# Two-layer graph kernel: first batch loaded and split by halves, last projection in the other PSUM banks, and a reordered loop

## The chip, the cores and the metric

The kernel runs on one core of a Trainium2 chip. The metric is device time in microseconds (us) of one execution. TensorE is written PE, its weight loads PEld, VectorE DVE, ScalarE ACT, GpSimd POOL, and SyncE SP; SP issues every DMA here.

## What is computed

16 graphs of 512 nodes and 256 features pass through two layers (`x`, `adj`, `nodemask` and the weights are inputs; the mask is all ones in the data):

```python
h = jnp.maximum(_layernorm(x, axis=-1), 0.0)
x = x + _L0_gnn_ref(h, adj, L0_gnn_kernel)     # relu((adj @ h) @ kernel) * (row of h not all zero)
h = jnp.maximum(_layernorm(x, axis=-1), 0.0)
x = x + _L1_gnn_ref(h, nodemask, adj, adj, L1_gnn_W_qkv, L1_gnn_W_out, L1_gnn_b_out)
# L1: 8 heads of 64; attn = 0.33*softmax(q k^T / 8) + 0.33*adj + 0.33*exp(-adj)
#     out = (attn @ v) @ W_out + b_out
```

## The kernel before

Every engine runs one hand-written instruction stream: `first()` (the front: weights, and batch 0 up to its queries, keys and values), then `body(b, p)` for b = 0 to 14, then `final(15, 1)`. A body does the attention of batch b and, between its pieces, the whole front of batch f = b + 1. The order inside each stream is written out by hand as a list of calls, one list for each engine; nothing schedules at run time. An instruction starts when its engine has finished the one ahead and the semaphores it names have arrived.

Each fp32 operand is split into two fp16 parts, high (HI) and low (LO), and each product is three matmuls: HI·HI, HI·LO, LO·HI (`PRODUCTS`, line 38, and `split_mm`). ACT usually makes the HI part (`hi_...`, `..._high`), DVE or POOL the LO part (`lo_...`, `..._low`).

PSUM is used as follows. `s_ps` holds two halves of 128x1024 for scores and for the products from which row maxima are taken. `f_ps` is two banks of 512 columns, used in turn by 20 products of a batch. `o_ps` is one bank for the attention output and for the projection. `m_ps` is one bank for small transposes.

Steps of a batch that the prediction names, in the order of the data:

- `adj_h1`: adj·h, 24 matmuls of 512 columns. `t_kernel`: times the layer's kernel, 24 of 256 columns. `relu_y`, `add_y`, then the second layer norm (`norm_stats`, `norm_var`, `norm_rstd` on POOL, `norm_bias`, `relu_norm`).
- `h2_transposes`: h turned, 8 transposes. `hi_h2T` (ACT) and `lo_h2T` (DVE) copy it to `hT`. `key_mean`: 8 matmuls of one column into `m_ps`, read by `mask_keys` (DVE), which also writes `hT`.
- `queries_keys` (8 uses of `f_ps`), `values` (4 uses). `hi_pair` and `lo_pair` write them to `slab`. SP moves the slab to the head layout in 12 DMAs for each four heads (`move_high`, `move_low`) and `move_maxima` adds the negated row maxima.
- `maxima_steps`: q·k products for the row maxima; `take_maxima` (DVE) reduces each 128x1024 block. `scores`, `exponentials` (ACT), `p_high`, `p_low` (fp16 parts of the exponentials), `attend` (48 matmuls of 64 or 65 columns for a head), `divide` (DVE), `pair_transposes`, `hi_pair_out`, `lo_pair_out`.
- `u_product`: the (adj + exp(-adj)) part, 24 matmuls of 512 columns. `projection`: 18 matmuls of 256 columns for each of four row tiles, of which 6 use the u part (`wc`) and 12 the heads (`wo`).
- `product_wc`, in the front only: the fused weight W_v·W_out, 16 matmuls of 256 columns in fp32 (two passes of 8).

In the front of before, PE does `adj_h1(0, 0)` only after `adj_lo` and `h_lo` of the whole batch; `product_wc` stands between `key_mean(0)` and `queries_keys(0, 0, Q)`. In the last batch `projection(b, 0)` to `projection(b, 3)` come last, through the single bank of `o_ps`, two tiles at a time, with `add_projection` between.

Of the kernel before, what the change touches and what calls it, by code (L numbers as in the profile page):

```python
# [78 lines left out]
def gnn_kernel(nc, x, adj, nodemask, k0, w_qkv, w_out, b_out, identity, bias_rows, out):  # L79
# [7 lines left out]
    with ExitStack() as ctx:  # L87
# [119 lines left out]
        ln_bias = sem("ln_bias")  # L207
        ln_relu = sem("ln_relu")
# [107 lines left out]
        def _(sp):  # L316
# [5 lines left out]
            def load_adj(f):  # L322

                wait(sp, adj_sum, NT * f)
                wait(sp, adj_lo, 2 * f)
                sp.dma_start(adj_sb[:], adj[f].rearrange("(t p) m -> p t m", p=P)).then_inc(adj_loaded, 16)

            def move_mask_bias(f, p):

                if f == 0:  # L330
                    sp.wait_ge(bias_stored, 16)
# [80 lines left out]
            def first():  # L412
                load_x(0)
                load_adj(0)
                load_k0()
                load_ident()
                load_mask_rows()
                load_out()
                load_qkv()
                load_b()  # L420
                store_mask_bias()
                move_mask_bias(0, 0)
                move_bias(0, 1)
                move_bias(0, 0)
                load_adj(1)
                load_x(1)
                move_high(0, 0)
                move_mask_bias(1, 1)
                move_low(0, 0)
                move_maxima(0, 0, 0)  # L430
                move_high(0, 1)
                move_low(0, 1)

            def body(b, p):
                before, load = after_first(b), has_load(b)
                if before:
                    store(b - 1, 1 - p)
                move_maxima(b, p, 1)
                if load:
                    load_adj(b + 2)  # L440
                move_bias(b + 1, 0)
                move_high(b + 1, 0)
                if load:
                    load_x(b + 2)
# [3 lines left out]
                if load:  # L448
                    move_mask_bias(b + 2, p)
# [3 lines left out]
            def final(b, p):  # L453
                store(b - 1, 1 - p)
                move_maxima(b, p, 1)
# [8 lines left out]
        def _(pe):  # L464
# [17 lines left out]

            def adj_h1(f, ft):

                if ft == 0:
                    pe.wait_ge(adj_lo, 2 * (f + 1))
                    pe.wait_ge(h_lo, 2 * f + 1)
                bank = f_bank(f, F_T + ft)
                split_mm(bank, lambda a, i: h_s[:, a, i, ft * P:(ft + 1) * P],
                         lambda c, i: adjT[:, c, i, :], NT).then_inc(f_full, 1)  # L490
# [158 lines left out]

            def turn_mask():  # L650
# [34 lines left out]
            def first():  # L685
                turn_mask()
                adj_h1(0, 0)
                adj_h1(0, 1)
# [3 lines left out]
                sum_batches()  # L692
                t_kernel(0, 1)
                h2_transposes(0, 0)
# [4 lines left out]
                product_wc()  # L699
                queries_keys(0, 0, Q)  # L700
                queries_keys(0, 0, K)
                queries_keys(0, 1, Q)
                maxima_steps(0, 0, 0, 0)
                queries_keys(0, 1, K)
                values(0, 0)
                maxima_steps(0, 0, 0, 1)
# [3 lines left out]
                values(0, 3)  # L710
                maxima_steps(0, 0, 0, 3)
                queries_keys(0, 2, Q)
                queries_keys(0, 2, K)
                maxima_transpose(0, 0)
                queries_keys(0, 3, Q)
                queries_keys(0, 3, K)

            def body(b, p):
# [9 lines left out]
                if before:  # L728
                    projection(b - 1, 0)
                maxima_steps(b, p, 1, 0)  # L730
                if before:
                    projection(b - 1, 1)
# [13 lines left out]
                scores(b, p, 2, 0)  # L746
                maxima_transpose(b, 1)
                scores(b, p, 2, 1)
                adj_h1(f, 1)
                scores(b, p, 3, 0)  # L750
                attend(b, p, 1, 0)
# [969 lines left out]
```

## Time and profile before

| | us |
|---|---|
| median of 3 runs | 1188.66 (1188.47 to 1189.11) |
| the profiled execution, its own time | 1187.82 |
| span of its instructions | 1186.0 |
| PE busy | 1149.6 (97%) |
| DVE busy | 1026.7 (87%) |
| ACT busy | 860.1 (73%) |
| POOL busy | 543.2 (46%) |

The span is what the trace covers; 1.8 us of the profiled execution lie around it. PE's busy time is a union of modelled, overlapping matmuls, so the distance from one matmul's start to the next one's says more than its duration: 512 columns show a duration of 0.38 us but follow each other every 0.22 us.

### The profile page before, as it was taken

How to read it: one execution, taken by the hardware profiler on the slowest of the kernel's cores; microseconds unless marked ns; L12 is line 12 of the kernel's file. 1: busy time of each engine (PE TensorE's matmuls, PEld its weight loads, DVE VectorE, ACT ScalarE, POOL GpSimd, SP SyncE). 2: the span in 40 equal slices, each digit the busy share in tenths (PEclk: the TensorE clock that was granted, in tenths of full speed). 3: DMA queues.
4: the chain of work that ended last, by engine and by line, in shares of the span. 5: the costliest groups of instructions: out<-in, count | busy, mean ns of one | idle time of the engine just before them, and what ended most of it. 6: DMA issues, size and time to landing. Idle time of an engine off the chain costs nothing.

```text
span 1186.0 us, 28989 instructions
## 1 busy us (share of the span) xinstructions
PE 1149.6 (97%) x11708; PEld 684.8 (58%) x11708; DVE 1026.7 (87%) x1734; ACT 860.1 (73%) x1303; POOL 543.2 (46%) x273
## 2 busy tenths in 40 slices
PE   3889999999999999999999999999999999999997
PEld 2446565656666556565556656556565656656566
DVE  5888888988889888898988889888898988889885
ACT  4479587686968769587685967769587685967753
POOL 1244627264281724627265282734627265272631
PEclk9899999999999999999999999999999999999999
DMA  3422506143060422506143070421505133060220
GB/s 140 117 55 62 123 2 154 31 103 82 3 165 19 112 73 56 129 2 149 36 102 83 1 167 19 112 73 51 134 2 147 37 95 90 2 165 20 54 72 20
DMA packets 85892, 90.70 MB, mean 76 GB/s; under 512 B 8576, under 2 KB 77312, under 8 KB 85760
## 3 DMA queue, kind: packets, MB, share of 16 engines
q1 hardware_dynamic: 85760, 88.86, 30.2%
q8 instruction: 93, 1.52, 0.6%
q14 instruction: 39, 0.32, 0.1%
HBM read 29.96 MB, written 8.40 MB: 32 GB/s over the span
## 4 chain that ended last, share of the span: by engine, by line
PE 68%; DVE 23%; issue 4%; ACT 3%; POOL 1%; DMA 1%; ACTq 0%; SPq 0%; DVEq 0%
PE f_ps L469 30%; PE o_ps L469 11%; DVE p_s L1295 9%; PE s_ps L571 5%; PE s_ps L593 4%; PE s_ps L595 4%; PE o_ps L614 4%; PE o_ps L618 4%; PE o_ps L616 3%; DVE p_s L1291 2%; ACT p_s L964 2%; PE m_ps L628 2%; DVE stats L1177 2%; DVE hT L1211 1%; POOL rstd L1618 1%
## 5 line engine op out<-in xcount | busy, mean ns | idle before, releaser
L1645 POOL TENSOR_TENSOR p_s<-p_f,p_s 128x1024 f16<-128x1024 f32 x126 | 274.6, 2196 | 453.2 <-DVE p_s L1291 240.4
L1285 DVE TENSOR_REDUCE maxima<-s_ps 128x2 f32<-128x1024 f32 x256 | 304.8, 1218 | 20.9 <-PE s_ps L571 20.9
L955 ACT ACTIVATE p_f<-s_ps 128x1024 f32<-128x1024 f32 x256 | 255.1, 1017 | 14.1 <-PE s_ps L595 14.1
L964 ACT ACTIVATE p_s<-p_f 128x1024 f16<-128x1024 f32 x204 | 208.2, 1050 | 7.9 <-PE o_ps L618 5.0
L614 PE MATMUL o_ps<-vh,p_s 128*128 128x65 f16 x2048 | 200.9, 194 | 0.6 <-DVE o_pair L1314 0.6
L618 PE MATMUL o_ps<-vh,p_s 128*128 128x65 f16 x2048 | 200.9, 193 | 0.0
L616 PE MATMUL o_ps<-vl,p_s 128*128 128x64 f16 x2048 | 200.7, 192 | 0.0
L614 PEld LDWEIGHTS o_ps<-vh,p_s 128*128 128x128 f16 x2048 | 186.7, 98 | 18.2 <-DVE o_pair L1314 1.3
L616 PEld LDWEIGHTS o_ps<-vl,p_s 128*128 128x128 f16 x2048 | 185.6, 98 | 16.8
L593 PE MATMUL s_ps<-qa,ka 128*128 128x512 f16 x512 | 194.3, 379 | 0.7 <-issue 0.6
L595 PE MATMUL s_ps<-qb,km 66*128 66x512 f16 x512 | 194.5, 380 | 0.0
L618 PEld LDWEIGHTS o_ps<-vh,p_s 128*128 128x128 f16 x2048 | 185.5, 97 | 0.0
L469 PE MATMUL f_ps<-hT,wqkv 128*128 128x512 f16 x768 | 181.5, 379 | 1.8 <-DVE slab L1212 0.6
L1295 DVE TENSOR_TENSOR p_s<-p_f,p_s 128x1024 f16<-128x1024 f32 x130 | 154.3, 1218 | 1.5
L879 ACT ACTIVATE slab<-f_ps 128x512 f16<-128x512 f32 x128 | 77.4, 605 | 86.5 <-PE f_ps L469 86.3
L1212 DVE SCALAR_TENSOR_TENSOR slab<-f_ps,slab 128x512 f16<-128x512 f32 x128 | 87.6, 685 | 50.6 <-ACT slab L879 48.8
L469 PEld LDWEIGHTS f_ps<-hT,wqkv 128*128 128x128 f16 x768 | 70.9, 97 | 95.4 <-issue 16.6
L1622 POOL TENSOR_TENSOR h_s<-h_f,h_s 128x1024 f16<-128x1024 f32 x32 | 68.3, 2133 | 92.3 <-ACT h_s L971 87.6
L879 ACT ACTIVATE uT<-f_ps 128x512 f16<-128x512 f32 x32 | 19.1, 596 | 109.9 <-PE o_ps L469 69.9
L469 PE MATMUL f_ps<-adjT,h_s 128*128 128x512 f16 x384 | 90.1, 385 | 5.5 <-POOL h_s L1622 5.5
L469 PE MATMUL o_ps<-wo,oT 128*128 128x256 f16 x768 | 94.5, 273 | 0.5 <-DVE oT L1320 0.5
L469 PE MATMUL f_ps<-wqkv,hT 128*128 128x512 f16 x384 | 91.2, 380 | 0.7 <-DVE slab L1212 0.4
(104 smaller groups left out, 1894.0 us busy)
## 6 DMA issues: line engine op xcount, KB each, us to landing
adj_sb<-in_adj SPq DMA_DIRECT2D x16, 1024.0 KB, 5.9
qa<-slab SPq DMA_DIRECT2D x128, 128.0 KB
ka<-slab SPq DMA_DIRECT2D x128, 128.0 KB
xin<-in_x SPq DMA_DIRECT2D x16, 512.0 KB, 6.9
km<-slab SPq DMA_DIRECT2D x64, 128.0 KB
qb<-slab SPq DMA_DIRECT2D x64, 128.0 KB
out<-x SPq DMA_DIRECT2D x15, 512.0 KB, 3.0
mask_all<-mask_bias_rows SPq DMA_DIRECT2D x16, 128.0 KB, 3.1
```

The lines of the kernel that those rows point to most:

```text
L469: last = nc.tensor.matmul(dst, lhs(a, i), rhs(c, i), start=open_group and n == 0, stop=close_group and n == len(steps) - 1)
L593: nc.tensor.matmul(s_ps[:, half, k, :], ka[:, h, cols], qa[:, h, :], start=True, stop=False)
L595: last = nc.tensor.matmul(s_ps[:, half, k, :], km[0:DH + 2, h, cols], qb[0:DH + 2, h, :], start=False, stop=True)
L614: nc.tensor.matmul(dst, hi, vh[:, p, jt, h, 0:DH + 1], start=jt == 0 and it == 0, stop=False, skip_group_check=True)
L616: nc.tensor.matmul(dst[:, 0:DH], hi, vl[:, p, jt, h, :], start=False, stop=False, skip_group_check=True)
L618: last = nc.tensor.matmul(dst, lo, vh[:, p, jt, h, 0:DH + 1], start=False, stop=jt == NT - 1, skip_group_check=True)
L879: nc.scalar.activation(dst, f_ps[:, i % 2, :], ACT.Copy, scale=scale, **more).then_inc(f_hi, 1)
L955: nc.scalar.activation(p_f[:, h % 2, half, :].rearrange("p (k n) -> p k n", k=2), s_ps[:, half], ACT.Exp, scale=DH ** -0.5).then_inc(s_fre ...
L964: nc.scalar.activation(p_s[:, h % 2, half, HI, :], p_f[:, h % 2, half, :], ACT.Copy).then_inc(p_hi[half][h % 2], 1)
L1285: nc.vector.reduce_max(maxima[:, h:h + 2, it], s_ps[:, j % 2], AX_X).then_inc(s_free[j % 2], 1)
L1295: nc.vector.tensor_tensor(p_s[:, h % 2, half, LO, :], p_f[:, h % 2, half, :], p_s[:, h % 2, half, HI, :], ALU.subtract).then_inc(p_lo[half ...
L1645: nc.gpsimd.tensor_tensor(p_s[:, h % 2, half, LO, :], p_f[:, h % 2, half, :], p_s[:, h % 2, half, HI, :], ALU.subtract).then_inc(p_lo[half ...
```

## The change

1. **First batch by halves.** x and adj of batch 0 are loaded as two DMAs each (`load_x0`, `load_adj0`), the layer norm runs over half the rows at a time (`half_norm_var`, `half_norm_rstd`, `half_norm_bias`), and the fp16 parts are made by halves on DVE and ACT (`adj0_high`, `h0_high`, `adj0_low`, `h0_low`), none on POOL. The second layer norm of batch 0 is by halves too.
2. **adj·h product by product.** `adj_h1` does HI·HI of all tiles, then HI·LO, then LO·HI (`adj_product`), so the low parts are waited for later.
3. **Front order.** The load of the layer's kernel goes ahead of adj; `product_wc` goes ahead of `h2_transposes`; weights' splits are spread differently.
4. **Loop order.** Calls change places on all five streams. Of the 16 `p_high` of a pass ACT now makes 14 and DVE 2 (13 and 3 before); of the 16 `p_low` DVE makes 6 and POOL 10 (8 and 8 before); `h_low(f, 0)` goes from POOL to DVE. On SP `load_x` and `load_adj` are issued ahead of the slab moves.
5. **Last projection in `f_ps`.** `project_last` does it in ten parts of 6 or 12 matmuls with both banks of `f_ps`; `u_product(15, 1)` is earlier.

The core of the diff:

```diff
+            def adj_product(f, ft, n):
+
+                a, c = PRODUCTS[n]
+                if f and ft == 0:
+                    if n == 0:
+                        pe.wait_ge(h_hi, 2 * f + 1)
+                        pe.wait_ge(adj_hi, 2 * f)
+                    elif n == 1:
+                        pe.wait_ge(adj_lo, 2 * f)
+                    else:
+                        pe.wait_ge(h_lo, 2 * f + 1)
+                bank = f_bank(f, F_T + ft) if n == 0 else f_ps[:, (F_T + ft) % 2, :]
+                for i in range(NT):
...
+            def project_last(b, half, part):
+
+                dst = f_ps[:, half, :].rearrange("p (k n) -> p k n", k=2)
+                if part == 0:
+                    both_evacuated(b, F_U + 1)
+                    pe.wait_ge(f_free[half], f_count(b, F_U + half))
+                else:
+                    pe.wait_ge(m_free, m_pair(b, part - 1) + 1)
...
 # the front's DVE stream
-                norm_var(0, 0)
-                norm_bias(0, 0)
+                half_norm_var(0, 1)
+                half_norm_bias(0, 0)
+                half_norm_bias(0, 1)
                 cast_mask()
-                adj_low(0, 0)
-                adj_low(0, 1)
-                h_high(0, 0)
+                adj0_high(0)
+                rows_used(0)
+                h0_high(0)
+                adj0_low(0)
+                sum_mask()
+                adj0_low(1)
+                h0_low(0)
...
 # SP's stream in a body
+                if load:
+                    move_mask_bias(b + 2, p)
                 move_maxima(b, p, 1)
                 if load:
+                    load_x(b + 2)
                     load_adj(b + 2)
                 move_bias(b + 1, 0)
                 move_high(b + 1, 0)
```

**PE, the front up to the first queries** (`s_ps<-ident,x` is the turning of W_v, `o_ps<-p_f,uT` is `product_wc`, `m_ps<-ident,o_pair` the mask's turn). Before:

```order
L653 MATMUL m_ps<-ident,o_pair 128x64
L469 MATMUL f_ps<-adjT,h_s 128x512 x24
L662 MATMUL s_ps<-mask_cols,ones 128x64
L670 MATMUL s_ps<-ident,x 128x128 x8
L469 MATMUL f_ps<-wk,hT 128x256 x12
L657 MATMUL o_ps<-row_sum,same_batch 64x1
L469 MATMUL f_ps<-wk,hT 128x256 x12
L511 MATMUL f_ps<-ident,h_f 128x128 x8
L526 MATMUL m_ps<-mean_cols,h_s 128x1 x8
L681 MATMUL o_ps<-p_f,uT 128x256 x8
L469 MATMUL f_ps<-hT,wqkv 128x512 x18
```

After:

```order
L527 MATMUL f_ps<-adjT,h_s 128x512 x4
L719 MATMUL m_ps<-ident,o_pair 128x64
L723 MATMUL o_ps<-row_sum,same_batch 64x1
L527 MATMUL f_ps<-adjT,h_s 128x512 x20
L728 MATMUL s_ps<-mask_cols,ones 128x64
L736 MATMUL s_ps<-ident,x 128x128 x8
L492 MATMUL f_ps<-wk,hT 128x256 x24
L747 MATMUL o_ps<-p_f,uT 128x256 x8
L555 MATMUL f_ps<-ident,h_f 128x128 x8
L570 MATMUL m_ps<-mean_cols,h_s 128x1 x8
L492 MATMUL f_ps<-hT,wqkv 128x512 x12
```

The first four products of adj·h now stand ahead of the mask's turn, and `product_wc` has moved from behind `key_mean` to ahead of the transposes of h.

**PE, a pass of the loop, around `key_mean`** (`m_ps<-mean_cols,h_s`; `s_ps` rows are scores, `o_ps` rows attention). Before:

```order
L511 MATMUL f_ps<-ident,h_f 128x128 x8
L593 MATMUL s_ps<-qa,ka 128x512
L595 MATMUL s_ps<-qb,km 128x512
L593 MATMUL s_ps<-qa,ka 128x512
L595 MATMUL s_ps<-qb,km 128x512
L526 MATMUL m_ps<-mean_cols,h_s 128x1 x8
L614 MATMUL o_ps<-vh,p_s 128x65
```

After:

```order
L662 MATMUL o_ps<-vh,p_s 128x65
L570 MATMUL m_ps<-mean_cols,h_s 128x1 x8
L637 MATMUL s_ps<-qa,ka 128x512
L639 MATMUL s_ps<-qb,km 128x512
L637 MATMUL s_ps<-qa,ka 128x512
L639 MATMUL s_ps<-qb,km 128x512
L637 MATMUL s_ps<-qa,ka 128x512
L639 MATMUL s_ps<-qb,km 128x512
L637 MATMUL s_ps<-qa,ka 128x512
L639 MATMUL s_ps<-qb,km 128x512
L492 MATMUL f_ps<-hT,wqkv 128x512 x6
```

Between the transposes and `key_mean` stood one half of scores; now both halves of an `attend` and one of scores stand there, and two halves of scores follow it ahead of the first queries.

**ACT, the same place** (`hT,f_sum` is `hi_h2T`, `p_f` an exponential, `p_s` a `p_high`, `gT` is `g_high`, `slab` is `hi_pair`). Before:

```order
L871 ACTIVATE h_f<-x,nbias,rstd 128x256 x4
L955 ACTIVATE p_f<-s_ps 128x1024
L879 ACTIVATE hT,f_sum<-f_ps 128x512 x2
L955 ACTIVATE p_f<-s_ps 128x1024
L964 ACTIVATE p_s<-p_f 128x1024 x2
L978 ACTIVATE gT<-e_sb 128x1024
L879 ACTIVATE slab<-f_ps 128x512
```

After:

```order
L949 ACTIVATE h_f<-x,nbias,rstd 128x256 x4
L1045 ACTIVATE p_f<-s_ps 128x1024 x2
L957 ACTIVATE hT,f_sum<-f_ps 128x512 x2
L1045 ACTIVATE p_f<-s_ps 128x1024
L1054 ACTIVATE p_s<-p_f 128x1024 x3
L957 ACTIVATE slab<-f_ps 128x512
```

Beside the two `hi_h2T`, five 128x1024 operations stood between the layer norm's relu and the first `hi_pair`; six stand there now.

## Rows read from the trace of the kernel before

**Rows 1.** Stretch, length; busy PE, PEld, DVE, ACT, POOL; PE clock, DMA share, GB/s.

```profile
0.00:14.95 14.95, 0.33 (x1) 0.21 (x2) 7.78 (x21) 6.75 (x14) 5.14 (x7) 1.00 0.76 277
...
64.66:135.56 70.90, 69.06 (x696) 39.48 (x695) 61.10 (x108) 55.35 (x86) 35.41 (x18) 0.98 0.34 79
135.56:1130.89 995.33, 991.56 (x10190) 591.17 (x10188) 879.49 (x1473) 745.76 (x1128) 476.70 (x236) 1.00 0.31 75
1130.89:1171.42 40.53, 39.67 (x559) 27.50 (x556) 36.01 (x54) 24.59 (x30) 13.61 (x6) 1.00 0.15 38
1171.42:1186.00 14.58, 9.02 (x76) 7.22 (x76) 3.43 (x7) 0.97 (x2) 0.00 (x0) 1.00 0.11 36
```

**Rows 2.** Chain that ended last, front: start us, us, what.

```profile
1.23 6.29 DMA adj_sb<-in_adj
...
9.55 2.34 ACT h_f L871 x8
...
14.95 7.34 PE f_ps L469 x24
...
31.89 2.17 PE f_ps L511 x8
...
34.47 4.43 PE o_ps L681 x16
38.90 2.60 PE f_ps L469 x12
```

**Rows 3.** Timeline of the front: start, duration, engine, [idle before].

```profile
4.79 1.41 DVE L1177 BATCH_NORM_STATS2 stats<-xin 128x6 f32<-128x256 f32 x4 [1.41 <-DMA xin<-in_x]
...
8.94 2.35 DVE L1217 TENSOR_TENSOR adjT<-adj_sb,adjT 128x1024 f16<-128x1024 f32 x2
...
57.55 0.57 SPq L377 DMA_DIRECT2D qb<-m_row  x1
...
60.94 1.29 DVE L1212 SCALAR_TENSOR_TENSOR slab<-f_ps,slab 128x512 f16<-128x512 f32 x2 [2.23 <-ACT slab L879]
...
64.66 2.76 PE L469 MATMUL f_ps<-gT,h_s 128*128 128x512 f16 x12
```

**Rows 4.** PE's busy time and granted clock in two short stretches.

```profile
32.00:36.00 4.00, 3.96 (x20) 0.50 0.14 38
...
70.70:74.00 3.30, 3.30 (x11) 0.55 0.00 0
```

**Rows 5.** Timeline of one pass around `key_mean`, in order of start.

```profile
527.10 1.06 PE L511 MATMUL f_ps<-ident,h_f 128*128 128x128 f32 x8
...
528.81 0.38 PE L595 MATMUL s_ps<-qb,km 66*128 66x512 f16 x1
529.28 0.35 PE L526 MATMUL m_ps<-mean_cols,h_s 128*128 128x1 f16 x8
...
530.56 1.22 DVE L1253 CAST_PREDICATED hT<-mask_all,m_ps 128x1024 f16<-128x1024 uint16 x1
...
532.04 1.46 PE L469 MATMUL f_ps<-hT,wqkv 128*128 128x512 f16 x6
...
533.61 0.60 ACT L879 ACTIVATE slab<-f_ps 128x512 f16<-128x512 f32 x1 [0.29 <-PE f_ps L469]
```

**Rows 6.** ACT's `p_high` in the page's costliest groups: busy, mean ns.

```profile
L964 ACT ACTIVATE p_s<-p_f 128x1024 f16<-128x1024 f32 x204 | 208.2, 1050 | 7.9 <-PE o_ps L618 5.0
```

**Rows 7.** Chain that ended last, from the last attention output on.

```profile
1171.44 0.17 DVE row_sums L1303
...
1172.33 0.67 PE m_ps L628 x4
...
1174.40 3.46 PE o_ps L469 x30
...
1178.63 4.12 PE o_ps L469 x36
1182.77 0.69 DVE x L1328
```

More of the change, by code:

```diff
@@ L481, in both_evacuated @@
                 pe.wait_ge(f_free[1], f_count(f, i))
-            def adj_h1(f, ft):
[L485 to L490, printed above, removed]
+            def adj_product(f, ft, n):
[10 more added lines that the diff above has]
+                for i in range(NT):
+                    if f == 0 and i % 2 == 0:
+                        if n == 0:
+                            pe.wait_ge(*((h0_hi, 1) if i == 0 else (h_hi, 1)))
+                            pe.wait_ge(adj0_hi[i // 2], 1)
+                        elif n == 1:
+                            pe.wait_ge(adj0_lo[i // 2], 1)
+                        else:
+                            pe.wait_ge(*((h0_lo, 1) if i == 0 else (h_lo, 1)))
+                    last = nc.tensor.matmul(bank, h_s[:, a, i, ft * P:(ft + 1) * P], adjT[:, c, i, :],
+                                            start=n == 0 and i == 0, stop=n == 2 and i == NT - 1)
+                if n == 2:
+                    last.then_inc(f_full, 1)
+            def adj_h1(f, ft):
+                for n in range(len(PRODUCTS)):
+                    adj_product(f, ft, n)
             def t_kernel(f, half):
@@ L648, in projection @@
                     last.then_inc(o_full, 1)
+            def project_last(b, half, part):
[3 more added lines that the diff above has]
+                    pe.wait_ge(f_free[half], f_count(b, F_U + half))
+                else:
+                    pe.wait_ge(m_free, m_pair(b, part - 1) + 1)
+                for k in range(2):
+                    rows = slice((2 * half + k) * P, (2 * half + k + 1) * P)
+                    tiles = range(KT) if part == 0 else (part - 1,)
+                    for i in tiles:
+                        for n, (a, c) in enumerate(PRODUCTS):
+                            lhs = uT[:, a, i, rows] if part == 0 else oT[:, a, i, rows]
+                            rhs = wc[:, c, i, :] if part == 0 else wo[:, c, i, :]
+                            last = nc.tensor.matmul(dst[:, k, :], lhs, rhs,
+                                                    start=part == 0 and k == 0 and i == 0 and n == 0,
+                                                    stop=part == PAIRS and n == len(PRODUCTS) - 1,
+                                                    skip_group_check=True)
+                if part == PAIRS:
+                    last.then_inc(o_full, 1)
             def turn_mask():
@@ L729, in body @@
                     projection(b - 1, 0)
+                    projection(b - 1, 1)
                 maxima_steps(b, p, 1, 0)
[L731 to L732 removed]
                 u_product(b, 0)
@@ L862, in relu_norm @@
             def relu_norm(f, p, layer, half):
-                act.wait_ge(ln_bias, 2 * f + layer + 1)
+                if f == 0 and half == 0:
+                    act.wait_ge(half_bias, layer + 1)
+                else:
+                    act.wait_ge(ln_bias, 2 * f + layer + 1)
                 src = xin if layer == 0 else x1[:, p]
```

478 lines of the change are left out of this document (282 added, 196 removed).

## The prediction

> **What bounds the kernel now.** First the busy time by stretch [rows 1]: from 135.56 to 1130.89 us, 14 passes of the loop in 995.33 us (71.1 us each), PE is busy for 991.56 us, DVE for 879, ACT for 746. So a pass lasts as long as PE's own matmuls, and the change adds and removes none that matter (72 matmuls of the last projection stay 72, the front keeps its counts). A new order can win only what PE does not get done: 14.6 us of the first 14.95 us are idle, and after 1171.42 us 5.6 us of 14.58. Second, the chain of the front [rows 2] says what PE waits for there. Third, the starts of single matmuls in a pass [rows 5]: the loop's PE is not perfectly dense, since a busy share hides waits of 0.2 us. Fourth, the chain at the end [rows 7].
>
> **The start (items 1 and 2).** Now x (512 KB) has landed at 4.79 us [rows 3] and adj (1024 KB) 2.73 us later, at 7.52 [rows 2]. At that rate, 1 MB in 2.73 us, I put the new loads in the order of SP's list: x's halves 4.1 and 4.8, identity, mask and k0 (0.33 MB) 5.9, adj's halves 7.3 and 8.6. adj as a whole comes 1.1 us later than before, behind k0. The layer norm of the first half starts 0.7 us earlier, with 0.7 + 0.4 us of statistics, 1.0 on POOL and 0.2 for the bias: 6.6. ACT's relus take 2.34 us for four tiles [rows 2]: 6.6 to 9.0. DVE's `h0_high(0)` follows `rows_used`, which waits for all four: 9.6. PE then starts at 9.65 instead of 14.95. It does not run through: the low parts on DVE cost 1.18 us for each half of adj (2.35 for two, [rows 3]) and about 0.65 for each half of h, with the mask's sums between: 10.75, 12.45, 13.1, and h's last one at 14.95. The first 12 products end near 15.6, the next 12 at 2.60 us for 12 [rows 2] near 18.2. Before, both ended at 14.95 + 7.34 = 22.29: **-4.1 us** at this point. What covered the old start (the weights' splits on DVE) has moved behind it: `lo_t(0, 1)` near 19.6, then `t_kernel` ends near 22.5 for 26.9 before.
>
> **`product_wc` (item 3).** Now PE ends `t_kernel` at 26.9 and starts the transposes at 31.89, 2.17 us long; `product_wc` then takes 4.43 us and the first queries start at 38.90 [rows 2]. In the new order it stands in the 5 us in which the second layer norm is computed: it waits for `copy_wvT` (24.5) and takes 16 x 0.216 = 3.5 us, to 28.0; the relus are due about 28.8, the transposes end at 29.9. So it costs nothing there, but its cover of the copies is gone: behind the transposes come two copies on ACT, the low ones on DVE and the mask, as in rows 5 where the transposes end at 528.14 and the queries start at 532.04 (3.9 us, other work between). I take 3.5: queries at 33.4, **-5.5 us**.
>
> **To the first pass.** From there before needed 21.2 us to the first scores, waiting in turn for DVE, which has 8 maxima, 12 low parts and the weights' splits in it. The same work on DVE, counted through in the new order, gives `take_maxima(0, 0, 7)` at 51.5 and its last `lo_pair` near 54.8, for 62.2 before (60.94 + 1.29, [rows 3]). One thing is worse. `maxima_transpose` has one `queries_keys` behind it, not two, and the row maxima must pass ACT and a DMA (issued at 57.55 before, 0.57 us of issue and 1.7 to land) ahead of the first scores: PE waits about 1 us there. Scores at 54.3; the first `u_product`, at 64.66 before, at 57.5: **-7.2 us** for the whole front. In pass 0, 70.90 us for what is 67.3 of matmuls (71.1 less two tiles of projection that it lacks), DVE's maxima hold PE; they are now ahead of `adj_parts`: **-0.5 us**.
>
> A page of the Trainium skill speaks against the halves: "DMA: Bandwidth & Descriptors", section Bandwidth, wants transfers of 1 MiB and has 0.95 us for 64 KB and 6.15 us for 1 MB, from which I estimate some 0.6 us fixed for each. Two more transfers would be 1.2 us, and the sum 1.2 us higher. The trace does not bear it out for transfers in flight together: adj landed 2.73 us behind x, not 6.15 [rows 2, 3].
>
> **The loop (item 4).** In rows 5 a matmul of 512 columns is followed by the next in 0.217 us (12 in 2.60, [rows 2]). The last score started at 528.81, so `key_mean` could at 529.03 and does at 529.28: 0.25 to 0.27 us lost in every pass, waiting for `h_high`. Now two halves of `attend` (0.72 each) and one of scores stand in front: 2.3 us after the transposes for 0.9, and the wait is gone. 15 x 0.27 = **-4.0 us**. The next wait, the queries at 532.04 for 531.82 possible, needs `mask_keys` (530.56 + 1.22). Its inputs come at the same distance behind the transposes or about 1 us later (ACT now does `exponentials(5, 1)` and (6, 0) ahead of `hi_h2T`), and PE arrives 4.25 us behind the transposes for 3.68. I leave that wait at 0.2 us, bounds 0 and 0.6. Loads shift by less than 3% of a pass: ACT +1.05 us (one `p_high`, [rows 6]), DVE about -1.9, POOL about +2.2, and POOL was busy for 477 of 995. SP's queue: `load_x` and `load_adj` go ahead of 13 slab moves of 8.5 us issue in all; adj waits for `adj_parts(f, 3)`, which comes at the same place as before, and the moves end some 10 us before the scores that need them. Nothing: 0.
>
> **The end (item 5).** After the last attention output (1171.42) PE waits 0.9 us for `divide`, does the transposes at 1172.33, waits for both copies until 1174.40, does the projection with a stop at 1177.88 (0.75 us, since tile pairs share `o_ps`) and ends at 1182.75 [rows 7]: 11.33 us. Now 36 of the 72 matmuls are ahead of that point, 12 cover `divide` (1.3 us), and behind the transposes (0.47) 12 cover the copies (1.4 with a little wait) and 12 end it (1.3): 4.5 us. The 36 moved ones cost 36 x 0.109 = 3.9 us before it, and a wait of 0.75 there goes. 11.33 - 4.5 - 3.9 + 0.75 = 3.7, less 0.4 because both output halves are now stored nearly together: **-3.3 us**. DVE must have the room: 36.01 of 40.53 us busy in the stretch before [rows 1], +1.7 for its share of `p_low` and +1.3 for the u part, against +3.9 on PE. It just holds. Bounds -1.5 and -4.
>
> **Sum.** -7.2 - 0.5 - 4.0 - 3.3 = -15.0 on the profiled execution's 1187.82: 1172.8. The median of the runs stood 0.84 above it, so **1173.7 us**.
>
> **Rivals.**
>
> *A, the loop keeps its length.* The wait at `key_mean` is passed on to the next one: PE is 0.27 us earlier and the bank chain (hi on ACT, lo on DVE) is not. For it: at `hi_pair` ACT was idle for only 0.29 us before the queries came [rows 5]. Against it: PE gets 0.9 us more work ahead of them. Then -11.0: 1177.7.
>
> *B, the loop gets slower.* ACT has six operations of 1 us, not five, between the relu and the first `hi_pair`; with 0.29 us of idle time before it, the second queries would wait for their bank. If the chain there is late by one `p_high` (1.05 us) in 15 passes, +15.8 against -11.0: about 1193.5, slower. It decides from 0.73 us for each pass on (11.0 / 15). Against it: scores of head 7 now stand ahead of the queries, 0.87 us of PE's time, which covers most of it.
>
> *C, the front's gain is held up.* k0 in front of adj and the single `queries_keys` behind `maxima_transpose`: if PE starts near 11.5 and the DVE chain to `take_maxima` is as long as before, some 3.5 us of the front's gain remain with `product_wc` hidden by others already. With the loop half won: 1180.
>
> *D, all short waits go.* 0.25 + 0.22 and the wait at the pair transposes (about 0.2): 15 x 0.67 = 10 us off the loop. 1167.7.
>
> *E, the clock.* PE ran at the lower level (1.2 GHz) from 32 to 36 us (0.50), behind an idle spell of 5 us, and again at 70.7 to 74 (0.55) behind sparse work [rows 4]. At half speed that is 2 and 1.5 us of PE's time. My front already has `product_wc` at the upper level; if the second spell goes as well, 1.5 us more: 1172.2. "TensorE: Matmul & The Clock Gate" of the Trainium skill (section HAM oscillation) has idle spells between bursts as what lowers the clock; by that rule a front with fewer spells gains, and the trace agrees as far as its two stretches go. The opposite is possible too: PE has nothing between 30.4 and 33.4 now, and a lower clock there would cost up to 2 us behind DVE's chain, partly hidden.
>
> **How the numbers follow.** Forecast case 1173.7 (1171 to 1176) 0.42, A 0.22, E 0.06, D 0.10, C 0.12, B 0.06, anything odd 0.02. The range keeps all but B and the far sides of C and D: 1166.5 to 1183. A measurement of this kernel can tell 0.2% (2.4 us) from no change; all but B and half of the odd ones lie beyond that on the fast side, with 0.03 left for gains that cancel: faster 0.90, same 0.03, slower 0.07.
>
> **What would show it.** In the changed trace: PE's first adj·h at 9 to 10.5 us and its 24th ended by 19; `product_wc` ahead of the transposes and the queries at 33 to 34; the first `u_product` at 57 to 59; passes of 70.8 to 71.0 us with no gap ahead of `key_mean` (A: 71.1 and a longer gap ahead of the queries; B: 72 and DVE or ACT named ahead of the second queries); 4 to 5 us from the last attention matmul to the last matmul. I am wrong first where DVE's order in the front holds PE at a place that I counted through as free.

## The result and the profile after

The median went from 1188.57 us (4 runs, 1188.24 to 1189.11) to **1175.07 us** (4 runs: 1172.98, 1175.0, 1175.13, 1175.4). The ratio is 0.9885, with a 95% interval of 0.9872 to 0.9897, so the change takes off 12 to 15 us. The forecast was 1173.7, in a range of 1166.5 to 1183.0. The profiled execution took 1175.4 us, 12.4 less than the one before; 1.8 us of it lie around its span again.

The same stretches as in [rows 1] (length; busy PE, PEld, DVE, ACT, POOL; PE clock, DMA share, GB/s), cut where the first product of `u_product` starts, at 60.99, 131.54 and 1122.60 us:

```profile
0.00:9.50 9.50, 0.00 (x0) 0.00 (x0) 5.91 (x21) 4.25 (x10) 3.41 (x7) 1.00 0.71 233
9.50:60.99 51.49, 41.47 (x193) 19.61 (x194) 42.26 (x82) 28.12 (x50) 10.02 (x6) 0.93 0.37 110
60.99:131.54 70.55, 68.54 (x697) 39.44 (x695) 60.29 (x103) 56.69 (x86) 38.45 (x20) 0.98 0.32 80
131.54:1122.60 991.06, 987.71 (x10195) 591.27 (x10193) 840.02 (x1448) 756.83 (x1147) 509.63 (x251) 1.00 0.29 76
```

PE is idle for 9.5 us at the start instead of 14.95, and in the 50 us behind that it was busy for only 41.5, at a mean clock of 0.93 as the column has it. Put beside the forecast, in us of the profiled execution:

| part | before | after | change | forecast |
|---|---|---|---|---|
| start to the first `u_product` | 64.66 | 60.99 | -3.7 | -7.2 |
| pass 0 | 70.90 | 70.55 | -0.35 | -0.8 (with its `key_mean`) |
| passes 1 to 13 | 927.16 | 921.99 | -5.2 | -3.5 |
| from `u_product(14, 0)` to the end | 123.28 | 120.07 | -3.2 | -3.6 |
| sum | 1186.0 | 1173.6 | -12.4 | -15.0 |

The end came out as worked out. The front brought half of what was forecast, and passes 1 to 13 brought half as much again as forecast.

**The front.** The chain that ended last (start us, us, what) answers to [rows 2]:

```profile
3.99 6.02 DMA adj_sb<-in_adj
10.03 1.06 ACT adjT L962
11.09 0.53 ACT h_s L967
...
11.66 1.04 PE f_ps L527 x2
...
13.29 5.51 PE f_ps L527 x20
...
24.98 5.41 PE o_ps L747 x16
...
34.76 4.16 PE f_ps L492 x12
```

adj's second half landed at 10.03, 1.4 us later than forecast, and PE stood still for 1.12 us until ACT had copied it and h's half (11.62); adj·h still ended at 18.64 (forecast 18.2). `product_wc` (L747) took 5.24 us, not 3.5, and the first queries started at 34.76 (33.4). The twelve of the first queries then took 4.84 us to the next product. PE's granted clock says why (columns: length, PE busy, clock, DMA share, GB/s):

```profile
25.00:30.20 5.20, 5.20 (x16) 0.67 0.04 10
34.70:38.50 3.80, 3.74 (x12) 0.66 0.40 133
67.00:70.00 3.00, 3.00 (x10) 0.50 0.23 51
```

Before, `product_wc` took 4.43 and the lower level stood at 32 to 36 us [rows 4]. In this execution the change moved the spells and did not remove them. What the column leaves out is the start. Three lines count PE's matmuls there, two of after and one of experiment 1 below, whose front is the same:

```profile
13.30:15.30 2.00, 2.00 (x5) 1.00 0.33 135
15.70:17.70 2.00, 2.00 (x11) 1.00 0.00 0
...
15.70:17.70 2.00, 2.00 (x6) 1.00 0.00 0
```

The products of adj·h follow each other every 0.43 us up to 15.6 in after and every 0.216 behind that, while the column has 1.00 for both. In experiment 1 the slow pace lasts until 18.1, and adj·h ends at 19.81 instead of 18.64. Before had it too, from 14.95 to 19.1.

**The loop.** Passes take 70.85 us, for 71.25 to 71.28. The place around `key_mean` in the timeline of after (start, duration, engine, operation, idle before), with the same steps as [rows 5]; here and below, rows of other instructions between those shown are left out:

```profile
521.38 1.92 ACT L1045 ACTIVATE p_f<-s_ps 128x1024 f32<-128x1024 f32 x2
521.39 1.04 PE L555 MATMUL f_ps<-ident,h_f 128*128 128x128 f32 x8
522.07 1.32 DVE L1318 CAST h_s<-h_f 128x1024 f16<-128x1024 f32 x1
522.27 0.19 PE L658 MATMUL o_ps<-vh,p_s 128*128 128x65 f16 x1
523.19 0.60 ACT L957 ACTIVATE hT<-f_ps 128x512 f16<-128x512 f32 x1
523.91 1.29 DVE L1329 TENSOR_TENSOR hT<-f_ps,hT 128x512 f16<-128x512 f32 x2 [0.51 <-ACT hT L957]
...
524.59 0.34 PE L570 MATMUL m_ps<-mean_cols,h_s 128*128 128x1 f16 x8
525.33 1.22 DVE L1387 CAST_PREDICATED hT<-mask_all,m_ps 128x1024 f16<-128x1024 uint16 x1
...
526.32 0.38 PE L639 MATMUL s_ps<-qb,km 66*128 66x512 f16 x1
526.81 0.38 PE L492 MATMUL f_ps<-hT,wqkv 128*128 128x512 f16 x1
```

No wait is left at `key_mean`. The queries could follow the last score at 526.54 and do at 526.81: 0.27 us, for 0.22 before. And the matmul behind the eight transposes starts 0.88 us after their start (522.27 - 521.39); before it took 1.04 (528.14 - 527.10). The experiments show how these hang together.

**The end.** From the last attention output to the last matmul: four transposes (L672), two copies, the last twelve products (L709), the last sum:

```profile
1166.82 0.45 PE m_ps L672 x4
1167.30 0.61 ACT oT L1073
1167.93 0.70 DVE oT L1454
1168.67 1.50 PE f_ps L709 x12
1170.20 0.69 DVE x L1470
```

The last attention matmuls end at 1165.35, so 4.8 us are left of the 11.33 in [rows 7] (forecast 4.5). The two copies are covered by twelve products but for 0.27 us (they end near 1168.40, the next start at 1168.67).

### The profile page after: what moved, and what is told of

It reads as the page before. It is cut to its first block, busy times and chain, and to the rows that moved or that the text cites. A ratio compares the mean times of both kernels' runs of the same rounds, so it can differ in the third digit from the quotient of the medians.

```text
span 1173.6 us, 29016 instructions
## 1 busy us (share of the span) xinstructions
PE 1144.9 (98%) x11708; PEld 684.8 (58%) x11708; DVE 988.4 (84%) x1712; ACT 870.3 (74%) x1319; POOL 570.1 (49%) x287
## 4 chain that ended last, share of the span: by engine, by line
PE 95%; DVE 3%; ACT 1%; issue 1%; DMA 1%; SPq 0%; DVEq 0%; ACTq 0%
PE f_ps L492 32%; PE o_ps L492 10%; PE s_ps L637 9%; PE s_ps L639 9%; PE f_ps L527 7%; PE s_ps L615 6%; PE o_ps L658 6%; PE o_ps L662 5%; PE o_ps L660 5%; PE m_ps L672 3%; PE f_ps L555 1%; DVE maxima L1419 1%; PE f_ps L709 1%; DMA adj_sb<-in_adj 1%; DVE o_pair L1448 0%
## 5 line engine op out<-in xcount | busy, mean ns | idle before, releaser
L1799 POOL TENSOR_TENSOR p_s<-p_f,p_s 128x1024 f16<-128x1024 f32 x154 | 334.4, 2180 | 499.4 <-ACT p_s L1054 291.1
L1045 ACT ACTIVATE p_f<-s_ps 128x1024 f32<-128x1024 f32 x256 | 251.5, 1023 | 15.6 <-PE s_ps L639 15.6
L1054 ACT ACTIVATE p_s<-p_f 128x1024 f16<-128x1024 f32 x220 | 228.8, 1060 | 17.0 <-PE o_ps L662 15.7
L492 PE MATMUL f_ps<-hT,wqkv 128*128 128x512 f16 x768 | 185.6, 381 | 5.9 <-issue 3.5
L1330 DVE SCALAR_TENSOR_TENSOR slab<-f_ps,slab 128x512 f16<-128x512 f32 x128 | 87.7, 685 | 51.8 <-ACT slab L957 51.5
L1429 DVE TENSOR_TENSOR p_s<-p_f,p_s 128x1024 f16<-128x1024 f32 x102 | 123.9, 1217 | 2.1 <-ACT p_s L1054 0.6
L527 PE MATMUL f_ps<-adjT,h_s 128*128 128x512 f16 x384 | 90.4, 385 | 10.6 <-DVE h_s L1346 9.5
L1787 POOL TENSOR_TENSOR gT<-e_sb,gT 128x1024 f16<-128x1024 f32 x32 | 68.1, 2128 | 47.0 <-ACT gT L1068 47.0
L492 PE MATMUL f_ps<-gT,h_s 128*128 128x512 f16 x384 | 89.9, 385 | 0.0
L492 PE MATMUL o_ps<-wo,oT 128*128 128x256 f16 x720 | 88.6, 273 | 0.0
```

The source lines that it names most:

```text
L492: last = nc.tensor.matmul(dst, lhs(a, i), rhs(c, i), start=open_group and n == 0, stop=close_group and n == len(steps) - 1)
L527: last = nc.tensor.matmul(bank, h_s[:, a, i, ft * P:(ft + 1) * P], adjT[:, c, i, :], start=n == 0 and i == 0, stop=n == 2 and i == NT - 1)
L1045: nc.scalar.activation(p_f[:, h % 2, half, :].rearrange("p (k n) -> p k n", k=2), s_ps[:, half], ACT.Exp, scale=DH ** -0.5).then_inc(s_fre ...
L1054: nc.scalar.activation(p_s[:, h % 2, half, HI, :], p_f[:, h % 2, half, :], ACT.Copy).then_inc(p_hi[half][h % 2], 1)
L1429: nc.vector.tensor_tensor(p_s[:, h % 2, half, LO, :], p_f[:, h % 2, half, :], p_s[:, h % 2, half, HI, :], ALU.subtract).then_inc(p_lo[half ...
L1799: nc.gpsimd.tensor_tensor(p_s[:, h % 2, half, LO, :], p_f[:, h % 2, half, :], p_s[:, h % 2, half, HI, :], ALU.subtract).then_inc(p_lo[half ...
```

## Experiments

Each was timed beside the kernel before on the same chip, and compared with the others by its ratio to it; "pass" is the distance of `u_product` starts in the middle of its trace.

**1. The new front alone**: streams of `first` from after, `body` and `final` from before.

> The new front (items 1 to 3) with the loop and the last batch in the old order (adj.h stays product by product). If the front's gain adds to the others, as the sum of the prediction has it: the first u_product near 61 us for 64.66, as in the changed kernel's trace, passes of 71.25 us, and 1188.6 - 3.7 - 0.4 = 1184.5 us. By the prediction's own term it would be 1180.9. Rival: the gain is given back in the first passes, since DVE is the bound there: 1188.

Measured: 1182.75 us, ratio 0.9952 (0.9937 to 0.9967). The first `u_product` starts at 61.35. Pass 0 takes 69.25 us, since the clock stays at 1.00 from 67 to 70 us where after had 0.50; the other passes take 71.25 as before. `product_wc` starts at 26.15 and takes 3.56 us.

**2. The new loop alone**: `body` of all engines from after, with adj·h product by product (item 2), which the front uses too.

> The new loop order (item 4, with adj.h product by product) with the old front and the old last batch. The changed kernel's trace has 70.9 us for a pass where before had 71.3: 13 or 14 passes x 0.4 = -5.2 to -5.6, so 1183.2 us. If the loop's gain depends on what the new front leaves behind, 1188. By the prediction's term (0.27 us for each of 15 passes) 1184.6.

Measured: 1180.96 us, ratio 0.9939 (0.9924 to 0.9953). Passes take 70.85 us, all of what after shows. 2.0 us more come from its front (first `u_product` at 62.69): with item 2 PE starts adj·h at 12.68 instead of 14.95, as soon as `h_s` is there. Experiment 1 has item 2 as well, and these 2.0 us, counted twice, are as much as the three parts add up to (15.4 us) above what they give together (13.5).

**3. The new end alone**: `final` from after.

> The last batch in the new order with the projection in the other banks (item 5), everything else old. The prediction's term is -3.3: 1185.3 us, with 4 to 5 us from the last attention matmul to the last matmul of the program. Rival: DVE is the bound of the last batch and its additional work gives half of it back: 1187.

Measured: 1185.93 us, ratio 0.9975 (0.9966 to 0.9984), which is -2.4 in the medians. In the profiled execution the part from `u_product(14, 0)` on takes 120.34 us, 2.9 less than before. The forecast was -3.3.

**4. `product_wc` back in its old place**, in the changed kernel:

```diff
-                product_wc()
                 h2_transposes(0, 0)
...
                 key_mean(0)
+                product_wc()
```

> The changed kernel with product_wc back behind key_mean. By the prediction product_wc costs nothing ahead of the transposes and would be a cover for the copies behind them: in the changed kernel PE has nothing for 3.3 us there and product_wc is 3.5 us at the upper clock level. If the copies' time is the same wherever product_wc stands, then the transposes start at 28.9 instead of 30.2 and the queries at 33.5 to 34 instead of 34.8: the old place would be as good or better, 1174 to 1175 us. If it costs its length on the path, as before, the queries start at 34.5 to 36 and the time is 1175 to 1177. The prediction's claim that the move saves some 1.4 us beyond the start's 4.1 stands if this kernel is above 1176.

Measured: 1174.29 us, ratio 0.9881 (0.9864 to 0.9897), not to be told from the changed kernel. PE began the transposes at 27.43 instead of 30.22, but at a clock of 0.54 and 0.50 from 25 to 34.7 us: `product_wc` took 6.1 us, and the queries started at 36.51 instead of 34.76. They then ran at the upper level (3.44 us for 4.84), and the first `u_product` is at 61.34. So the new place of `product_wc`, as such, won nothing that the times show.

**5. `key_mean` alone moved**, in the kernel before:

```diff
-                key_mean(f)
                 attend(b, p, 4, 0)
+                key_mean(f)
                 attend(b, p, 4, 1)
```

> The kernel before with one move on TensorE: key_mean(f) stands behind attend(b, p, 4, 0) instead of ahead of it, in every pass; nothing else changes. Theory (the wait at key_mean was a loss of its own): 0.25 to 0.27 us less in each of 15 passes, passes of 71.0 us instead of 71.27, about -4.0 us, so 1184.3. Rival (the wait is passed on, since what ends it is not key_mean's place but the chain behind it, whose next member on TensorE then waits): passes of 71.27, 1188.3. Second rival, from the trace of after, in which a pass is 0.40 us shorter: all of that comes from this place, 1182.3; the transposes followed by attend would then have no part in it.

The first rival's numbers came: 1187.85 us, ratio 0.9998 (0.9988 to 1.0008), passes of 71.26. Its timeline:

```profile
526.74 1.07 PE L511 MATMUL f_ps<-ident,h_f 128*128 128x128 f32 x8
...
528.18 0.68 DVE L1204 CAST h_s<-h_f 128x1024 f16<-128x1024 f32 x1
528.78 1.28 DVE L1211 TENSOR_TENSOR hT<-f_ps,hT 128x512 f16<-128x512 f32 x2
529.39 0.34 PE L526 MATMUL m_ps<-mean_cols,h_s 128*128 128x1 f16 x8
530.19 1.22 DVE L1253 CAST_PREDICATED hT<-mask_all,m_ps 128x1024 f16<-128x1024 uint16 x1
...
530.97 0.38 PE L595 MATMUL s_ps<-qb,km 66*128 66x512 f16 x1
531.67 0.38 PE L469 MATMUL f_ps<-hT,wqkv 128*128 128x512 f16 x1 [0.32 <-DVE hT L1253]
```

The wait at `key_mean` is gone and the queries wait 0.48 us instead of 0.22 (from 531.19, one matmul behind the last score, to 531.67). From the transposes' start to the queries it is 4.93 us, and in [rows 5] 4.94. What sets this distance is by these rows the chain `hi_h2T`, `lo_h2T`, `mask_keys`, and `mask_keys` starts behind the second `lo_h2T`, not behind `key_mean`.

**6. `key_mean` moved back**, in the changed kernel, ahead of the half of `scores` (6, 1).

```diff
                 attend(b, p, 4, 0)
+                key_mean(f)
                 scores(b, p, 6, 1)
                 attend(b, p, 4, 1)
-                key_mean(f)
```

> The changed kernel with key_mean(f) back in front of scores(b, p, 6, 1), one attend (0.72 us) behind the transposes of h2. Theory (what sets the pass is the distance from the transposes to the end of mask_keys, in which lo_h2T and not key_mean comes last; TensorE may stand still at key_mean or at the queries, the sum counts): about 0.4 us of waiting for h_high before key_mean, about 0 to 0.1 before the queries instead of 0.27; passes of 70.9 to 71.05 us, 0 to +2.5 us in all, 1175.1 to 1177.5. Rival (the wait at key_mean is a loss of its own and the queries' 0.27 stays): passes of 71.25 to 71.3, +6 us, 1181.

Measured: 1178.98 us, ratio 0.9921 (0.9906 to 0.9937), passes of 71.20: between the two, and beyond the theory's end of 71.05.

```profile
519.91 2.14 POOL L1799 TENSOR_TENSOR p_s<-p_f,p_s 128x1024 f16<-128x1024 f32 x1 [2.02 <-DVE p_s L1425]
...
520.59 1.04 PE L555 MATMUL f_ps<-ident,h_f 128*128 128x128 f32 x8
...
521.26 1.33 DVE L1318 CAST h_s<-h_f 128x1024 f16<-128x1024 f32 x1
...
522.65 0.35 PE L570 MATMUL m_ps<-mean_cols,h_s 128*128 128x1 f16 x8 [0.30 <-DVE h_s L1318]
...
526.21 0.59 PE L492 MATMUL f_ps<-hT,wqkv 128*128 128x512 f16 x2
```

`attend(4, 0)` to `key_mean` takes 1.19 us for 0.72, so 0.47 is lost there, and nothing at the queries, as the theory has it: distance 5.62 us, for 5.42 in after. That is +0.20. Another 0.11 stand at two `maxima_steps` later in the pass (0.58 and 0.61 us for 0.54 each), which the theory had not foreseen.

**7. The scores directly behind the transposes**, in the changed kernel:

```diff
-                attend(b, p, 4, 0)
                 scores(b, p, 6, 1)
+                attend(b, p, 4, 0)
                 attend(b, p, 4, 1)
```

> The changed kernel with scores(b, p, 6, 1) directly behind the eight transposes of h2 and attend(b, p, 4, 0) behind it, so that the transposes have scores behind them as they had before. Theory (of the 0.40 us that a pass lost, 0.16 come from there: the eight transposes took 1.04 us to the next matmul's start with scores behind them and 0.88 with attend): 1.04 us again, passes of 71.01 us, +2.4 us in all, 1177.5. Rival (the 0.16 us come from scores instead of attend ahead of the transposes, or from elsewhere): passes stay at 70.86, 1175.1.

Measured: 1173.42 us, ratio 0.9875 (0.9862 to 0.9889), passes of 70.86: the rival's number, for neither's reason.

```profile
519.24 1.92 ACT L1045 ACTIVATE p_f<-s_ps 128x1024 f32<-128x1024 f32 x2
519.25 1.04 PE L555 MATMUL f_ps<-ident,h_f 128*128 128x128 f32 x8
520.30 0.10 PEld L637 LDWEIGHTS s_ps<-qa,ka 128*128 128x128 f16 x1 [0.25 <-ACT p_f L1045]
...
523.19 1.23 DVE L1387 CAST_PREDICATED hT<-mask_all,m_ps 128x1024 f16<-128x1024 uint16 x1
...
524.67 0.59 PE L492 MATMUL f_ps<-hT,wqkv 128*128 128x512 f16 x2
```

The 1.05 us are back, and they are not a property of the transposes: the scores wait for the exponential that frees their half of `s_ps`. But the queries wait 0.10 instead of 0.27, and the distance from transposes to queries is 5.42 as in after. Again a wait only changed its place. In the four traces in which PE waits for the queries' operands (before, 5, after, this one) the queries start 0.25 or 0.26 us behind the end of `mask_keys` (531.78, 531.41, 526.55 and 524.42), which bears the chain out. That the other engines' new order is needed for it is not tested: no run has PE's new order with the other streams as before.

**8. Idle matmuls ahead of `product_wc`**, in the changed kernel: nine of 512 columns whose result nobody reads, where PE stood idle.

```diff
+                pe.wait_ge(any_ready, 1)
+                fill(o_ps[:], 9)
                 product_wc()
```

> The changed kernel with 9 matmuls of 512 columns that nobody reads, into o_ps ahead of the first batch's product_wc, where TensorE stood idle. Theory (product_wc took 5.2 us instead of 3.5 because TensorE's clock was granted at its lower level, 0.67 in the mean, after the gaps from 20 to 25 us): the stretch runs at 1.0, product_wc takes 3.5 us and the transposes behind it end near 28.9 instead of 30.2. On the whole time up to -1.3, 1173.8, if the queries follow it; 0 if relu_norm and the split of h' behind the transposes or the lower clock in the queries take it back. Rival (the fillers stand in the way and the clock does not answer): product_wc still 5.2, and later by up to 2 us, 1176 to 1177.

**9. The same with 15 more behind `key_mean(0)`**, where PE waited for the queries' operands.

> The same, and 15 more such matmuls behind key_mean(0), where TensorE waits 3.4 us for the queries' operands. Theory (the lower clock in the first queries, 0.66, is the step that held the front): the twelve matmuls of the first queries take 2.7 to 2.9 us instead of 4.84, first take_maxima near 37.5 instead of 40.2, first u_product near 58.5 instead of 61.0, total -2.5 against the changed kernel, 1172.6. Rival (VectorE's chain of slab evacuations and take_maxima holds this stretch, busy nearly without a gap from 42 to 55 us): first u_product still 60.5 to 61, 1175 +- 0.5.

The clock in the first two of the stretches shown above, first with nine:

```profile
25.00:30.20 5.20, 5.19 (x27) 1.00 0.13 20
34.70:38.50 3.80, 3.43 (x10) 0.65 0.51 176
```

and with all 24:

```profile
25.00:30.20 5.20, 4.53 (x24) 1.00 0.04 7
34.70:38.50 3.80, 3.11 (x17) 1.00 0.31 102
```

With nine, `product_wc` takes 3.56 us, but so it does without them in experiments 1 and 7, whose front is that of after, so this trace alone does not show that the fillers did it. With 24, the first queries take 3.44 instead of 4.84 and the first `u_product` starts at **58.55**, 2.4 us earlier than in after. VectorE's chain, the rival of experiment 9, follows. The medians are 1172.16 (ratio 0.9867, 0.9852 to 0.9882) and 1172.69 (0.9875, 0.9859 to 0.9892; four runs from 1171.2 to 1175.6). Both intervals overlap that of the changed kernel, so a gain in the whole time is not shown; what is shown of the front stands below the table.

**10. adj of batch 0 in one DMA** (`load_adj0` for the whole tensor, one semaphore), in the changed kernel.

> The changed kernel with the first batch's adj loaded by one DMA instead of two halves, at the same place in SyncE's order; x stays in halves. Theory (halves let the work on the first half start, and the second half's late landing, 10.03, holds only two matmuls): the whole lands near 9.5, TensorE's first adj product starts near 11 instead of 9.5, and adj by h ends near 18.7 as now: 1174.8 to 1175.4. Rival (each further transfer costs about 1.2 us, as the bandwidth section of the Trainium skill's page 'DMA: Bandwidth & Descriptors' would make it): it lands near 8.8, adj by h ends 1.2 earlier near 17.5, 1173.9. Third (halves are worth what was forecast of them): TensorE ends adj by h 1.5 later, 1176.5.

Measured: 1173.76 us, ratio 0.9880 (0.9864 to 0.9896). adj landed at 9.1, PE started at 10.24 instead of 9.51, and adj·h ended at 18.67 for 18.64. A pair of traces does not settle what the halves are worth: adj·h ends between 18.50 and 19.83 in the seven with halves and the same loads (after, 1, 4, 6 to 9), as a rule later where PE's pace doubles later. No difference shows in the medians either. The first `u_product` at 59.65 is 1.3 us earlier only because the first queries ran at the upper level in this execution.

**11 and 12. Both fillers with adj in one DMA, and both fillers with k0 loaded behind adj's halves.**

> The changed kernel with the 9 and the 15 idle matmuls of the runs before and adj of the first batch in one DMA. Theory: the queries stay at the upper clock in every run, first u_product 58.5, no second spell at the lower clock; adj in one DMA gives nothing by itself (its 1.3 us in its own run were queries that happened to run at the upper clock): 1172.2, ratio 0.9865. Rival (the two add): 1171.

> The changed kernel with the same idle matmuls, adj in two halves, and k0 loaded behind them instead of in front. Theory: adj's halves land about 0.9 us earlier (7.3 and 9.1), but TensorE's first product still waits for rows_used on VectorE (8.95) and then h_s; its second group, which waited for the copies of the second half on ScalarE (10.03), comes 0.9 earlier, so adj by h ends near 18.2 instead of 18.7; k0's split follows at 9 to 10 and t_kernel is not delayed: -0.4, 1172.1. Rival (k0's parts come late on VectorE, whose order is fixed): t_kernel starts 0.5 to 1 later, 1173.3.

Measured: 1173.14 (ratio 0.9878, 0.9859 to 0.9896) and 1174.37 (0.9881, 0.9868 to 0.9895). Neither beats the changed kernel beyond its interval. In 12 it is clear why; ACT's copy of k0 and the step of DVE that waits for h (timeline):

```profile
9.21 0.63 ACT L1110 ACTIVATE wk<-p_f 128x512 f16<-128x512 f32 x1 [7.20 <-DMA p_f<-in_L_gnn_kernel]
...
12.21 0.17 DVE L1318 TENSOR_SCALAR row_used<-h_sum 128x4 f32<-128x4 f32 x1 [4.38 <-ACT h_f L956]
```

ACT copies k0's HI part ahead of the relus of the layer norm, so k0's late landing held all of h: PE started at 12.76 instead of 9.51, and fillers won most of that back. My expectation had looked at VectorE's order alone. In 11 adj's single DMA took 7.4 us to land (landing at 10.86) where experiment 10 had 5.6, for the same load.

The new front in all these traces, in us. "Full pace" is the start from which products of adj·h follow each other every 0.22 us; "to `u_product`" is the distance from the end of adj·h to the first `u_product`:

| kernel | adj·h starts | full pace | adj·h ends | `product_wc` | first queries | first `u_product` | to `u_product` | clock 67 to 70 | pass 0 |
|---|---|---|---|---|---|---|---|---|---|
| after | 9.51 | 15.6 | 18.64 | 5.24 | 4.84 | 60.99 | 42.35 | 0.50 | 70.55 |
| 1, front alone | 9.60 | 18.1 | 19.81 | 3.56 | 5.13 | 61.35 | 41.54 | 1.00 | 69.25 |
| 4, `product_wc` late | 9.77 | 15.3 | 18.50 | 6.10 | 3.44 | 61.34 | 42.84 | 1.00 | 68.92 |
| 6, `key_mean` back | 10.89 | 16.3 | 19.08 | 5.25 | 3.44 | 60.03 | 40.95 | 1.00 | 69.19 |
| 7, scores first | 9.73 | 17.7 | 19.83 | 3.56 | 5.13 | 60.78 | 40.95 | 1.00 | 68.92 |
| 8, nine fillers | 9.42 | 16.9 | 19.26 | 3.56 | 5.13 | 60.21 | 40.95 | 1.00 | 68.92 |
| 9, 24 fillers | 9.49 | 15.8 | 18.60 | 3.56 | 3.44 | 58.55 | 39.96 | 1.00 | 68.92 |
| 10, adj whole | 10.24 | 16.3 | 18.67 | 5.24 | 3.44 | 59.65 | 40.97 | 1.00 | 68.92 |
| 11 | 12.02 | 18.2 | 20.62 | 3.56 | 3.44 | 60.59 | 39.97 | 0.60 | 71.24 |
| 12 | 12.76 | 19.0 | 21.33 | 3.56 | 3.44 | 61.28 | 39.95 | 1.00 | 69.93 |

`product_wc` takes 3.56 us or above 5, the queries 3.44 or about 5, by the granted clock alone. Experiments 1, 6 and 7 have the front of after, unchanged, and still differ from it and from each other in both: the level of either is not the same in every execution. The column "to `u_product`" shows what it costs. With both fillers it is 39.95 to 39.97 us in three traces of three. Without the second filler each of the seven has at least one of the two at the lower level: 40.95 or 40.97 us in four, 42.35 in after with both (1 and 4, with the old loop or the old place of `product_wc`, have 41.54 and 42.84). So one lower spell costs 1.0 us and the two cost 2.4, nine fillers alone (40.95, as in 6 and 7 without any) show no gain, and 24 win 1.0 to 2.4 us, by what the execution would have had without them.

## Why the prediction was right, and where it was not

**Start.** PE's first adj·h at 9.51 (forecast 9.65) and its end at 18.64 (18.2) hold in number. The way there does not: adj's second half came at 10.03, not 8.6, and PE's products ran at half pace until 15.6, a term that the sum did not have though [rows 2] showed it (24 products in 7.34 us, where 24 x 0.217 is 5.2). What hid both are the low parts on DVE, which the sum did have and which came as counted (adj's at 10.6 and 12.35, h's at 14.7): the first 12 products ended at 16.05 for 15.6. That the pace rose in time was luck: in experiments 1 and 7, with the same front, it rose at 18.1 and 17.7, and adj·h ended at 19.8, outside the "ended by 19" of the signs; in 6 and 8 it ended at 19.08 and 19.26. The estimate from the Trainium skill ("DMA: Bandwidth & Descriptors", Bandwidth) was 0.6 us for each further transfer, so 0.6 for the one of experiment 10 and not the 1.2 that its expectation has. The trace does not show it: adj·h ended at the same time with one transfer fewer (18.67 for 18.64). But that end varies by 1.3 us between executions, so 0.6 us is not excluded either.

**`product_wc`.** The step that failed is "takes 16 x 0.216 = 3.5 us, to 28.0": it was costed at the upper level, and in the new place, behind a stretch from 20 to 25 us in which PE was busy for 2.8 of 5 us, it got 0.67 and took 5.24, as in experiments 6 and 10 (PE busy for 3.0 and 2.8 us, 0.67). It takes 3.56 in the six others that have it there, with fillers ahead of it (8, 9, 11, 12: PE busy for 4.5 to 4.8 of the 5 us) or without (1 and 7: 3.7 us). In after the relus ended at 28.98 as forecast (28.8), so the transposes were late for this reason alone.

**To the first pass.** "Scores at 54.3" was 57.6. The same step at the upper level (experiment 9) has the last `take_maxima` at 51.25 to 52.47 (forecast 51.5), `maxima_transpose` at 52.77, scores at 55.17 and `u_product` at 58.55. So the count of VectorE's work was right to 0.3 us, and 2.4 of the 3.5 us that were missing at `u_product` are the clock. The other 1.1 are mostly one sum of mine: behind the last `take_maxima` PE is busy for 0.3 us more, then come the transpose (0.44), six products (1.3) and a wait of 0.66 for the row maxima, 2.7 us, and I had allowed 1.6. The clause of rival E that a lower clock "would cost up to 2 us" behind PE's new idle spell (31.4 to 34.7) came in after: 1.4 us on the queries. The rule that idle spells between bursts lower the clock ("TensorE: Matmul & The Clock Gate" of the Trainium skill, HAM oscillation) fits experiments 9, 11 and 12, where both spells are filled and neither step is at the lower level; it is also not the whole of it, since experiments 6 and 10 left both spells as they were and the queries ran at 1.00, and in 1 and 7 `product_wc` did.

**Pass 0.** -0.8 was forecast with its `key_mean`, -0.35 measured, because the lower level stood at 67 to 70 us in this execution. In experiments 4, 7, 8, 9 and 10, with the same loop or (7) one exchange in it, it did not, and pass 0 took 68.92 us, 2.0 less than before: rival E's "if the second spell goes as well", a gain that the profiled execution of after missed.

**The loop.** -0.27 a pass was forecast, -0.40 measured. "The wait is gone" is right of the whole order, and the reason that I gave is not enough: experiment 5 moves `key_mean` alone and wins nothing. That is rival A, true for that edit. What counts, by the traces of before, after and experiments 5 to 7, is the dead time of PE between the transposes and the queries: 0.16 (scores waiting for an exponential), 0.27 (`key_mean`) and 0.22 (queries), 0.65 in all before, and 0.27 in after. In after the chain to `mask_keys` is 0.48 us longer (ACT does two exponentials ahead of `hi_h2T`, within my "at the same distance behind the transposes or about 1 us later"), but PE has 0.87 us more work beside it. The 0.16 I had not seen as a wait, and no rival had it: D counted the two others and the pair transposes. Rival B did not come: nothing waits ahead of the second queries.

**The end.** -3.3 forecast; -2.9 in the trace of the end alone, -2.4 between medians, inside the bounds of -1.5 and -4.

**The number.** 1175.07 for 1173.7: the gain of the front was over-estimated by 3.5 us, those of pass 0 and of the end by 0.4 each, and that of passes 1 to 13 under-estimated by 1.7, which partly cancelled. So the forecast's 1.4 us of error in the median is partly luck: the front gave half of its term in the profiled execution, and the loop's larger gain stood in for it.

## What to carry to other kernels

A short wait may be removed only together with the chain behind it: measure from the producer's start (here the transposes) to the last consumer (the queries), and put work inside that distance, as moving one step inside it only moves the wait. Read the pace of matmuls from the distance of their starts: the clock column had 1.00 where 512 columns took 0.43 us each. Cost a product that is moved next to idle time at both clock levels, since the level there may differ from one execution to the next and is worth more than the move (here 1.7 us on 3.5). Before delaying a load, look through every engine's stream for who reads it first, not only the engine that bounds the stretch.

## What the runs showed of the hardware

**A matmul's pace at the start.** In every trace, before included, the first products of adj·h follow each other every 0.43 us and later ones every 0.216, while the profile's clock column has 1.00 for both. The change of pace came between 15.3 and 19.1 us, at different times with the same front (15.6, 16.3, 17.7 and 18.1 in after and experiments 6, 7 and 1).

**A cast beside GpSimd.** `h_high(f, 1)`, a cast of 128x1024 from fp32 to fp16 on VectorE, takes twice as long in the new order. All instances in after, then in before (durations min/median/max in ns):

```profile
L1318 DVE CAST h_s<-h_f x16: 684/1331/1337, 29.6 to 1089.0; 128x1024 f16<-128x1024 f32 x16
```

```profile
L1204 DVE CAST h_s<-h_f x17: 681/683/694, 11.9 to 1098.9; 128x1024 f16<-128x1024 f32 x17
```

In after a `p_low` of POOL runs beside it (520.71 to 522.84 for a cast from 522.07 to 523.40); before, POOL was idle at that place. The cast ends 0.54 to 0.56 us after POOL's operation in after and in experiments 6 and 7, as if it had waited for it. This agrees with the Trainium skill, "SBUF — State Buffer", section Who interferes with whom: such a cast can take a port pair that VectorE shares with GpSimd, and whoever comes second waits until the other's instruction has ended. Experiment 2 has one pass in which POOL's operation came later against the cast, and it tells waiting from running at half speed:

```profile
736.72 2.13 POOL L1659 TENSOR_TENSOR p_s<-p_f,p_s 128x1024 f16<-128x1024 f32 x1 [2.01 <-DVE p_s L1307]
...
737.89 1.51 DVE L1216 CAST h_s<-h_f 128x1024 f16<-128x1024 f32 x1
```

They overlap for 0.96 us here (0.77 in after), and the cast is longer by the same 0.19 us: it ends 0.55 us behind POOL's again. At half speed during the overlap it would take 0.68 + 0.48 = 1.16 us, not 1.51. In after the longer cast costs nothing, since `key_mean` comes 1.2 us later; in experiment 6 it is why `key_mean` waited 0.47 us.

**What varies.** The granted clock of one and the same stretch differed between kernels that are alike up to it (0.66 in after, 1.00 in experiment 6, at 34.7 to 38.5 us), and one adj transfer of 1 MB landed after 5.6 us in one kernel and 7.4 in another. Together with pass 0 (68.92 us at the upper level, 70.55 and 71.24 with a lower spell) these are as large as the differences between most of the variants of the front. The shortest run of the changed kernel, 1172.98 us, had a mean clock of 0.998 where the other three had 0.995.
